# The wait of the score matmuls on the exponential, set per key tile instead of per pair of key tiles

**Profile.** One profiled execution on the slowest core, in us unless ns is written; L12 is line 12 of the kernel. 1 busy time (PEld: TensorE's weight loads), 2 busy tenths in 40 slices (PEclk: granted clock), 3 DMA queues, 4 the chain that ended last, 5 costly groups with the idle time before them and its releaser, 6 DMA issues.

```text
span 1796.1 us, 25638 instructions; the slowest of 8 cores (1778.2 to 1796.1 us)
## 1 busy us (share of the span) xinstructions
PE 1712.9 (95%) x8456; PEld 752.1 (42%) x8456; DVE 743.3 (41%) x1028; ACT 639.4 (36%) x1043; POOL 219.8 (12%) x326
## 2 busy tenths in 40 slices
PE   5999999999999999999999999999599989999995
PEld 2333333444444444444444444444234434444443
DVE  0134334226355343434434344343254645453374
ACT  0167777655312333333333333333143123131122
POOL 4000100009541000000000000000000000001000
PEclk9999999999999999999999999999899999999998
DMA  9625550637466566555666556554544654826515
GB/s 143 96 44 95 97 97 1 192 41 126 96 143 113 108 112 116 93 100 107 115 119 133 99 111 115 109 100 85 110 123 74 129 115 85 187 55 120 116 35 193
DMA packets 84750, 190.70 MB, mean 106 GB/s; under 512 B 11024, under 2 KB 44432, under 8 KB 82864
## 3 DMA queue, kind: packets, MB, share of 16 engines
q0 software_dynamic: 39696, 128.22, 41.6%
q1 hardware_dynamic: 44640, 57.17, 11.0%
q10 hardware_dynamic: 288, 3.67, 1.0%
HBM read 280.94 MB, written 29.36 MB: 173 GB/s over the span
## 4 chain that ended last, share of the span: by engine, by line
PE 86%; DMA 7%; issue 2%; ACT 2%; DVE 1%; POOL 1%; SPq 0%; ACTq 0%; DVEq 0%; POOLq 0%
PE ps L624 51%; PE ps L450 11%; PE ps L807 6%; DMA wgroup<-wd 3%; PE ps L615 2%; PE ps L599 2%; PE ps L463 2%; PE ps L479 2%; DMA wkv<-wkv 2%; PE ps L692 2%; PE ps L482 2%; PE ps L584 2%; DMA zscratch<-zt 1%; PE ps L506 1%; PE ps L498 1%
## 5 line engine op out<-in xcount | busy, mean ns | idle before, releaser
L624 PE MATMUL ps<-tsum,wsum 128*128 128x512 bf16 x1392 | 305.2, 379 | 0.0
L624 PE MATMUL ps<-xm,wgroup 128*128 128x512 bf16 x928 | 209.8, 379 | 0.0
L624 PEld LDWEIGHTS ps<-tsum,wsum 128*128 128x128 bf16 x1392 | 136.2, 98 | 164.2
L861 ACT ACTIVATE e<-ps 128x1024 bf16<-128x1024 f32 x192 | 148.4, 808 | 62.4 <-PE ps L463 62.4
L624 PEld LDWEIGHTS ps<-xm,wgroup 128*128 128x128 bf16 x928 | 90.8, 98 | 109.3
L1135 DVE SCALAR_TENSOR_TENSOR hact<-ps,fmisc,silu 128x512 bf16<-128x512 f32 x70 | 52.5, 750 | 183.8 <-ACT silu L922 183.1
L450 PE MATMUL ps<-xbuf,wq 128*128 128x512 bf16 x512 | 126.5, 381 | 0.0
L1182 DVE TENSOR_TENSOR p<-ps,p 128x512 f32<-128x512 f32 x58 | 40.0, 692 | 195.6 <-PE ps L624 195.6
L450 PE MATMUL ps<-att,wo 128*128 128x512 bf16 x512 | 117.6, 379 | 0.0
L913 ACT CAST zt<-ps 128x512 bf16<-128x512 f32 x128 | 74.7, 583 | 112.5 <-PE ps L584 92.7
L1411 POOL DMA_DIRECT2D wgroup<-wu x64 | 34.3, 538 | 593.4 <-PE ps L624 576.3
(11 more groups left out here) (157 smaller groups left out, 2233.4 us busy)
## 6 DMA issues: line engine op xcount, KB each, us to landing
wgroup<-wu POOLq DMA_DIRECT2D x64, 512.0 KB, 8.4
wgroup<-wg POOLq DMA_DIRECT2D x64, 512.0 KB, 12.6
wgroup<-wd POOLq DMA_DIRECT2D x56, 512.0 KB, 10.3
zscratch<-zt SPq DMA_DIRECT2D x128, 128.0 KB, 6.8
zset<-zscratch SPq DMA_DIRECT2D x12, 1024.0 KB, 16.2
wq<-wq POOLq DMA_DIRECT2D x16, 512.0 KB, 7.0
wo<-wo POOLq DMA_DIRECT2D x16, 512.0 KB, 9.6
r<-x SPq DMA_DIRECT2D x8, 1024.0 KB, 11.1
```

The lines of the kernel that those rows point to most:

```text
L624: mm = t.matmul(out, weights[:, k, :], moving[:, k, :], start=(first and k == 0), stop=(k == 7), skip_group_check=True)
L861: s.activation(out=e3[n % NE][:, :, c0:512], in_=pS[:, n % 2, :, c0:512], func=AF.Exp, scale=0.125).then_inc(sc_e, 1)
```

**Starting point.**

| | us |
|---|---|
| median of three runs | 1799.16 (1798.64 to 1891.73) |
| the profiled execution, its own time | 1797.67 |
| its span, slowest core | 1796.1 |
| TensorE matmul busy (share of the span) | 1712.9 (95%) |
| ScalarE busy | 639.4 (36%) |
| VectorE busy | 743.3 (41%) |

**Computes.**

```python
q = (x @ Wq.T)...; k = (x @ Wk.T)...; v = (x @ Wv.T)...
scores = jnp.einsum('bqhd,bkhd->bhqk', q, k) / np.sqrt(HEAD_DIM)
scores = jnp.where(mask, scores, neg)        # same segment, k_pos <= q_pos
probs = jax.nn.softmax(scores, axis=-1)
out = jnp.einsum('bhqk,bkhd->bqhd', probs, v)
x = _layernorm(x + out @ Wo.T)
...
x = _layernorm(x + ffn(x))
```

**Change tried.** The scores of every step n from 2 on wait for the exponential of step n-2 (`sc_e >= n - 1`); before, only even steps waited, for the exponential of step n-1 (`sc_e >= n`).

```diff
             if kt == 0:
                 t.wait_ge(ve_f, gi + 1)
-            if n >= 2 and n % 2 == 0:
-                t.wait_ge(sc_e, n)
+            if n >= 2:
+                t.wait_ge(sc_e, n - 1)
             for a in range(2):
                 i = t.matmul(pS[:, n % 2, a, c0:512], k3[...], q_slot(gi)[...], start=True, stop=True)
```

**Effect.** Change in run time: -0.3%.

| | before | after |
|---|---|---|
| median of nine runs, us | 1799.99 | 1794.94 |
| ratio, 95% interval | | 0.997 (0.9961 to 0.9979) |
| span of the profiled execution, slowest core, us | 1796.1 | 1793.4 |
| first to last score matmul, core 3, us | 89.3 to 333.2: 243.9 | 87.9 to 327.0: 239.1 |

The kernel is faster by 0.3%, 5.4 us of 1800 (3.8 to 7.0 by the interval).

What follows compares the result with a forecast made beforehand. TensorE's order of work was taken to bound attention. A gain of 1 to 2 us and a cost of 1 us nearly cancel: 1799.16 less 1 us, about 1798 us, range 1792 to 1804.

Steps and rivals of the forecast that it cites:

- What bounds the stretch: Attention, 88 to 336 us: TensorE's matmuls set the time, busy 244.12 of 248.00 us; ScalarE, busy 176.73 us, has slack.
- The size of the gain: Score matmuls standing still for an exponential: 2.7 us in 9 waits at most, of which 1 to 2 us gained.
- What would come back in front of the odd step: Odd step's scores still need the later exponential; only the even step's, about half of 0.56 us, move into the wait.
- The cost of the new waits: Ahead of the odd steps' scores: 95 new waits at 0.01 us each, 1 us in all.
- The way to a slower time: New wait breaks four score matmuls in two: 0.37 us, 95 times, 35 us, about 1834 us; slower by over 2%: 0.02.
- ScalarE hands nothing back: ScalarE, fed a little sooner, would find the next scores ready but waits for TensorE anyway, so no gain from it.

**Why the prediction was right in direction and range, and wrong in the size of the gain.**

**What bounds the stretch** was read rightly: TensorE's order of work. Scores start at the first moment that it and the wait allow, and the 4.8 us by which the stretch of score matmuls became shorter are nearly all of the kernel's gain.

**The size of the gain is the step that failed.** The prediction put all that could be won at 2.7 us, the idle time that the profile names ahead of the score matmuls, and counted 1 to 2 us of it as a gain, for a net gain of about 1 us (1798 us). The kernel gained 5.4 us, to 1794.94. The main cause, shown: before the change TensorE started the even step's scores late in 45 of 95 double steps, by 6.3 us in all, because it waited for an exponential whose buffer only the odd step's scores write. The change removed all 6.3 us; 2.1 us came back in front of the odd step's scores and 0.5 us more fell away elsewhere, so the score stretch shortened by 4.8 us, from 243.9 to 239.1 us. With exponentials of half the width the stretch was 237.5 us and no start was late, with either form of the wait, so nothing but the exponentials had delayed those starts.

The profile named a wait in only 9 of the 45 places. A matmul of 512 columns has a record of 0.38 us, but the next may start 0.21 us after it; the part of a wait that lies under such a record is booked as busy. Of the 6.3 us, 2.5 us lay there, and 1.1 us were idle times of at most 0.15 us that the profile puts down to no wait. These 1.1 us could have been seen: TensorE's idle time in the stretch was 3.88 us by the same profile, not 2.7. With the wait loosened only at 34 late double steps for which the profile names no wait, and left alone elsewhere, the stretch still fell by 2.3 us, to 241.6 us. The Trainium skill, page Perfetto Trace Analysis, section Tensor Engine Instruction (MATMUL, LD_WEIGHTS), says that the end of a matmul in a profile is estimated and not observed; the trace agrees, with records of 0.38 us at a spacing of 0.21 us. The warning stood in the notes to the profile too, that ends of matmuls are modelled, and was not applied to the row of waits.

**That the time fell into the range** of 1792 to 1804 us says little for the working: the range allowed for a gain of 7 us where about 1 us was forecast.

**What would come back in front of the odd step** was seen: the odd step's scores were to need the later exponential still, and 0.7 to 1.7 of the 2.7 us were to be lost again. The exponentials took back 1.4 us, all of it in the 11 places with the longest waits, where the odd step's scores now start 0.14 us after the exponential's end. In the other 34 they start 0.18 us or more after it, and nothing held them up. What the prediction lacked was these 34 places, whose gain is kept whole. The other 0.6 of the 2.1 us is neither exponentials nor a price of the added waits: between the two steps' scores the sum is 17.36 us before and 19.44 us after the change, and with exponentials of half the width 18.00 us with the waits of after and 17.99 us with those of before. As much fell away between the two matmuls of a step (1.4 us before, 0.7 us after), and is most of the 0.5 us elsewhere.

**The cost of the new waits** was put too high: 0.01 us for each of 95 was assumed, 1 us in all. In the 50 double steps that had not been late, the odd step's scores came 0.02 us later after the change, all taken together, and with exponentials of half the width the added waits made no difference (237.513 us with them, 237.516 without). Only when the added waits stood beside the old ones, already met, was the stretch 0.7 us longer, in 20 of 95 places; why there is open.

**The way to a slower time** that was named, 0.37 us lost at each break of the four score matmuls, 35 us in all, did not happen: the added waits alone, which make the same 95 breaks, cost 0.7 us in all.

**ScalarE hands nothing back**, the prediction said. Its pauses ahead of the exponentials did fall, from 62.4 to 58.0 us, but as part of the same shorter order of work; it is not shown that this won anything on its own.

**What to carry to other kernels.**

Do not take the waits that a profile names behind matmuls for all that a wait costs. Measure from start to start: where a matmul that waits begins a fixed time after another engine's instruction ends (0.14 us here), the wait binds, named or not, and its price is the start less the quickest start of its kind. In a double buffer, let each use wait for its own buffer: one wait for both holds up the first use whenever the later end is late, here in 45 of 95 cases for 6.3 us, while 95 second waits that were already met cost between nothing and 0.7 us in all.

**What the runs showed of the hardware.**

A score matmul held up by an exponential started 0.14 us after that exponential's recorded end, in all 45 places alike (0.143 to 0.146 us on the eight cores). Where nothing held it up, it still started 0.10 us later than the columns of the matmul ahead account for, in every double step.
